# Second cross attention: row sums split between a PSUM bank on VectorE and GpSimd, with one output bank and a shared ring

**Profile.** The page is one execution under the profiler, slowest core; times in us unless marked ns, Lnnn a source line. Parts: engine busy times, 40 slices in busy tenths (PEclk is TensorE's granted clock), DMA queues, the critical chain, the costliest instruction groups (busy, mean ns, idle before and its releaser), DMA issues.

```text
span 3758.9 us, 52556 instructions
## 1 busy us (share of the span) xinstructions
PE 3263.3 (87%) x21028; PEld 1051.4 (28%) x21028; DVE 2913.1 (77%) x3116; ACT 1923.6 (51%) x2219; POOL 1646.1 (44%) x783
## 2 busy tenths in 40 slices
PE   7988888888888889977988899888988899889983
PEld 3421111111111534332222232222322233222332
DVE  5489999999995456758788877878788878888646
ACT  4357777777778554423444444444434444344441
POOL 4210000000000307744676676766766676666780
PEclk7589999999999899988999999999999999999996
DMA  1010000000000000000000000000000000000000
GB/s 57 0 37 1 1 1 1 1 1 1 1 1 1 29 7 0 0 12 1 1 1 1 1 1 1 1 1 1 1 1 1 1 1 1 1 1 1 1 1 6
DMA packets 8033, 16.61 MB, mean 4 GB/s; under 512 B 993, under 2 KB 4322, under 8 KB 7682
## 3 DMA queue, kind: packets, MB, share of 16 engines
q1 hardware_dynamic: 7810, 13.49, 1.1%
HBM read 12.97 MB, written 0.52 MB: 4 GB/s over the span
## 4 chain that ended last, share of the span: by engine, by line
PE 57%; DVE 30%; issue 8%; POOL 2%; ACT 2%; DMA 0%; SPq 0%; DVEq 0%; POOLq 0%; ACTq 0%
PE ps_s L379 20%; PE ps_o L379 16%; PE ps_t L379 10%; PE ps_m L379 10%; DVE arena_a L1104 9%; DVE arena_a L1083 7%; DVE mpart L921 6%; DVE mpart L923 2%; DVE recip L1112 1%; POOL arena_a L1532 1%; DVE mx L1017 1%; DVE arena_e L1120 1%; ACT probs L1262 1%; ACT arena_b L1262 1%; DVE arena_b L1009 0%
## 5 line engine op out<-in xcount | busy, mean ns | idle before, releaser
L1083 DVE TENSOR_REDUCE arena_a<-ps_m 128x2 f32<-128x988 f32 x798 | 943.1, 1182 | 364.5 <-PE ps_m L379 364.5
L1532 POOL TENSOR_TENSOR arena_a<-arena_a,probs 128x1024 f32<-128x1024 f32 x256 | 607.9, 2374 | 429.0 <-ACT probs L1403 427.0
L1403 ACT ACTIVATE probs<-ps_s 128x1024 f32<-128x1024 f32 x408 | 405.2, 1022 | 674.8 <-PE ps_s L379 674.8
L1532 POOL TENSOR_TENSOR arena_a<-arena_a 128x1024 f32<-128x1024 f32 x248 | 663.6, 2676 | 124.6 <-ACT arena_a L1403 106.4
L921 DVE TENSOR_REDUCE mpart<-ps_m 128x2 f32<-128x988 f32 x551 | 650.4, 1180 | 71.5 <-PE ps_m L379 35.6
L379 PE MATMUL ps_s<-arena_b,arena_c 64*128 64x512 f16 x4896 | 664.1, 377 | 0.0
L1403 ACT ACTIVATE arena_a<-ps_s 128x1024 f32<-128x1024 f32 x408 | 403.2, 1020 | 413.5 <-PE ps_s L379 413.5
L1262 ACT ACTIVATE probs<-ps_s 128x1024 f32<-128x1024 f32 x408 | 401.7, 1023 | 145.8 <-PE ps_s L379 144.5
L379 PE MATMUL ps_m<-arena_c,arena_b 64*128 64x494 f16 x1596 | 304.0, 378 | 193.9 <-DVE arena_a L1083 193.3
L1262 ACT ACTIVATE arena_b<-ps_s 128x1024 f32<-128x1024 f32 x408 | 400.0, 1021 | 82.6 <-PE ps_s L379 81.7
L923 DVE TENSOR_REDUCE mpart<-ps_t 128x1 f32<-128x494 f32 x553 | 368.7, 667 | 61.5 <-PE ps_m L379 28.8
(11 more groups left out here) (257 smaller groups left out, 3644.3 us busy)
## 6 DMA issues: line engine op xcount, KB each, us to landing
arena_c<-in_ctx_t SPq DMA_DIRECT2D x4, 816.0 KB, 8.3
arena_e<-in_wq_s SPq DMA_DIRECT2D x1, 1024.0 KB, 4.8
arena_d<-in_qw SPq DMA_DIRECT2D x1, 576.0 KB, 5.0
x<-in_x SPq DMA_DIRECT2D x1, 512.0 KB, 4.2
arena_e<-in_wff SPq DMA_DIRECT2D x1, 512.0 KB, 5.8
arena_d<-in_wo_s SPq DMA_DIRECT2D x1, 512.0 KB, 4.3
arena_d<-in_wq_c SPq DMA_DIRECT2D x1, 512.0 KB, 3.4
arena_d<-in_wo_c SPq DMA_DIRECT2D x1, 512.0 KB, 4.3
```

What stands on the lines that cost most here:

```text
L1083: dve.tensor_reduce(mpart1[:, h % 2, 2 * p:2 * p + 2], pair1(e)[:, :, 0:MW], AX.X, ALU.max).then_inc(sem("m1_free"), 1)
L1403: act.activation(probs1[n % NSLOT1], ps_s[:, n % 2, :], ACT.Exp).then_inc(sem("p1_exp"), 1)
L1532: pool.tensor_tensor(acc, first, probs1[(KT * h + kt) % NSLOT1], ALU.add).then_inc(sem("c_add_g"), 1)
```

**Timings so far.**

| what | value |
|---|---|
| time, median of 3 | 3751.28 us (3738.56 to 3751.36) |
| profiled execution: its own time / its span | 3760.71 us / 3758.9 us |
| TensorE matmul busy | 3263.3 us (87%) |
| VectorE busy | 2913.1 us (77%) |
| ScalarE busy | 1923.6 us (51%) |
| GpSimd busy | 1646.1 us (44%) |
| L1083, VectorE reduces a pair of maxima | 798 times, mean 1182 ns |
| L1104, VectorE adds 1024 columns, both accumulator and slot in `arena_a` | 136 times, mean 2204 ns |
| L1104, VectorE adds 1024 columns, slot in `probs` | 128 times, mean 1650 ns |
| L1532, GpSimd adds 1024 columns, slot in `arena_a` / in `probs` | 248 / 256 times, mean 2676 / 2374 ns |

**Computes.**

```python
def cross_attention(x, context, gamma, ctx_gamma, W_q, W_kv, W_out):
    xq = layer_norm(x, gamma)
    c = layer_norm(context, ctx_gamma)
    q = (xq @ W_q).reshape(B, N, HEADS, DIM_HEAD).transpose(0, 2, 1, 3) * SCALE
    k, v = split(c @ W_kv)                      # 64 columns each
    sim = jnp.einsum('bhid,bjd->bhij', q, k)
    attn = jax.nn.softmax(sim, axis=-1)
    out = jnp.einsum('bhij,bjd->bhid', attn, v)
    return out.transpose(0, 2, 1, 3).reshape(B, N, INNER) @ W_out
```

**Modification.** VectorE's share of the row sums becomes 33 operations on 512 columns per head (the first half of the tiles whose number, from 2 on, isn't a multiple of three), gathered in the PSUM bank `ps_t`. GpSimd takes the other half of those tiles and the whole of the rest, 50 adds per head. VectorE folds the bank into GpSimd's accumulator once per head. The heads share one output bank, `ps_o`, so a head's first product with the values waits for the copy of the head before. The shifts and the sums go through the first bank of `ps_m`, in one order of events with the maxima; ScalarE copies them out, the sums to SBUF, from where VectorE takes the reciprocal in four parts. The first values product of odd heads is put one pair later.

```diff
@@ -103,10 +103,9 @@
 KTS1, PER1 = H * KT, 4 * NCH
 NSLOT1 = 6
 LEAD1 = 6
-EVAC1, SUMS1, RECIP1, TURN1 = 3, 6, (9, 11), 47
-ADDS_V = [1] + list(range(4, KT, 3))
-ADDS_G = [t for t in range(3, KT) if t not in ADDS_V]
-NAV, NAG = len(ADDS_V), len(ADDS_G) + 1
+SUMS1, RECIP1, SCALE1 = 6, (10, 12, 14, 16), (18, 20)
+HALVES1 = [t for t in range(2, KT) if t % 3]
...
+def ring_events1():
+    events = [(max_due1(PER1 * h + p), "max", h, p) for h in range(H) for p in range(PER1)]
+    events += [(max_due1(PER1 * h + PER1 - 1) + 1 if h else 0, "turn", h, 0) for h in range(H)]
+    events += [(KT * (h + 1) + SUMS1, "sums", h, 0) for h in range(H)]
+    return sorted(events, key=lambda e: e[0])
...
+def ring_schedule1():
+    at, e = {}, FIRST1
+    for n in range(0, KTS1, 2):
+        at[n, 0] = at[n, 1] = at[n, 2] = -1
+        for point, due in ((0, n + 0.5), (1, n + 1), (2, n + 2)):
+            if EVENTS1[min(e + (point == 0), len(EVENTS1) - 1)][0] <= due:
+                at[n, point] = e
+                e += 1
+    assert e == len(EVENTS1) - 1, e
+    return at
+RING1 = ring_schedule1()
+def pv_schedule1():
+    at = {n: [m for m in (n - 2, n - 1) if m >= 0] for n in range(0, KTS1 + 2, 2)}
+    for h in range(1, H, 2):
+        n = KT * h + 1
+        at[n].remove(KT * h)
+        at[n + 2].insert(0, KT * h)
+    return at
+PVS1 = pv_schedule1()
...
+def freed1(e):
+    _, kind, h, p = EVENTS1[e]
+    if kind == "max":
+        return "m1_free", PER1 * h + p + 1
+    return ("c_shifted" if kind == "turn" else "c_sum_read"), h + 1
...
-        acc_v1 = [view(arena_a, 3072 + 2 * HALF * i, [2 * HALF]) for i in range(2)]
+        s_raw = view(arena_d, 5632, [HALF])
...
             def turn1(h):
                 pe.wait_ge(sem("m1_final"), h + 1)
-                pe.wait_ge(sem("qc_read"), H)
-                if h >= 2:
-                    pe.wait_ge(sem("c_recip"), 2 * (h - 1))
                 for t in range(NT):
                     f = t // 4
-                    last = mm(obank[h % 2][64 * f:64 * f + 64, (t % 4) * P:(t % 4 + 1) * P], rows1[:, t, :], ident16[:, :])
+                    last = mm(pair_m[64 * f:64 * f + 64, 0, (t % 4) * P:(t % 4 + 1) * P], rows1[:, t, :], ident16[:, :])
                 last.then_inc(sem("c_turned"), 1)
+            def sums1(h):
+                pe.wait_ge(sem("c_fold"), h + 1)
+                for f in range(2):
+                    last = mm(pair_m[64 * f:64 * f + 64, 0, :], ones[:, 0:64], acc_g1[h % 2][:, f * HALF:(f + 1) * HALF])
+                last.then_inc(sem("c_sums"), 1)
+            def ring_event1(e):
+                _, kind, h, p = EVENTS1[e]
+                if e >= 3:
+                    name, count = freed1(e - 3 if e < PER1 else e - 1)
+                    pe.wait_ge(sem(name), count)
+                if kind == "max":
+                    max_pair1(e, h, p)
+                elif kind == "turn":
+                    turn1(h)
+                else:
+                    sums1(h)
...
                 if kt == 0:
-                    pe.wait_ge(sem("c_shifted"), h + 1)
+                    pe.wait_ge(sem("qc_read"), H)
+                    if h:
+                        pe.wait_ge(sem("c_evac"), h)
                 pe.wait_ge(sem("p1_exp"), n + 1)
                 for f in range(2):
-                    last = mm(obank[h % 2][64 * f:64 * f + 64, :], v1[:, kt, :],
+                    last = mm(ps_o[64 * f:64 * f + 64, :], v1[:, kt, :],
                               probs1[n % NSLOT1][:, f * HALF:(f + 1) * HALF], kt == 0, kt == KT - 1)
                 last.then_inc(sem("o1_mm"), 1)
-            def sums1(h):
-                pe.wait_ge(sem("c_add_g"), NAG * (h + 1))
-                pe.wait_ge(sem("c_evac"), h + 1)
-                for f in range(2):
-                    last = mm(obank[h % 2][64 * f:64 * f + 64, :], ones[:, 0:64], acc_g1[h % 2][:, f * HALF:(f + 1) * HALF])
-                last.then_inc(sem("c_sums"), 1)
...
             for n in range(0, KTS1, 2):
                 scores1(n)
-                if issued + 1 < H * PER1 and max_due1(issued + 1) <= n + 0.5:
-                    pair_due1(n + 0.5)
+                if RING1[n, 0] >= 0:
+                    ring_event1(RING1[n, 0])
                 scores1(n + 1)
-                pair_due1(n + 1)
-                for m in (n - 2, n - 1):
-                    if m >= 0:
-                        pv1(m)
-                    h, kt = divmod(m, KT)
-                    if kt == SUMS1 and h >= 1:
-                        sums1(h - 1)
-                pair_due1(n + 2)
-                for m in (n, n + 1):
-                    h, kt = divmod(m, KT)
-                    if kt == TURN1 and h < H - 1:
-                        turn1(h + 1)
-            pv1(KTS1 - 2)
-            pv1(KTS1 - 1)
-            sums1(H - 1)
+                if RING1[n, 1] >= 0:
+                    ring_event1(RING1[n, 1])
+                for m in PVS1[n]:
+                    pv1(m)
+                if RING1[n, 2] >= 0:
+                    ring_event1(RING1[n, 2])
+            for m in PVS1[KTS1]:
+                pv1(m)
+            ring_event1(len(EVENTS1) - 1)
...
-            def add_v(h, kt):
-                i = ADDS_V.index(kt)
+            def add_half1(h, kt):
+                i = HALVES1.index(kt)
                 dve.wait_ge(sem("p1_exp"), KT * h + kt + 1)
-                acc = acc_v1[h % 2]
+                half = probs1[(KT * h + kt) % NSLOT1][:, 0:HALF]
                 if i == 0:
-                    if h >= 2:
-                        dve.wait_ge(sem("c_add_g"), NAG * (h - 1))
-                    first = probs1[KT * h % NSLOT1]
+                    if h:
+                        dve.wait_ge(sem("c_fold"), h)
+                    else:
+                        dve.wait_ge(sem("qc_read"), H)
+                    dve.tensor_copy(ps_t[:, :], half).then_inc(sem("c_add_v"), 1)
                 else:
                     dve.wait_ge(sem("c_add_v"), NAV * h + i)
-                    first = acc
-                dve.tensor_tensor(acc, first, probs1[(KT * h + kt) % NSLOT1], ALU.add).then_inc(sem("c_add_v"), 1)
+                    dve.tensor_tensor(ps_t[:, :], ps_t[:, :], half, ALU.add).then_inc(sem("c_add_v"), 1)
+            def fold1(h):
+                dve.wait_ge(sem("c_add_v"), NAV * (h + 1))
+                dve.wait_ge(sem("c_add_g"), NAG * (h + 1))
+                acc = acc_g1[h % 2][:, 0:HALF]
+                dve.tensor_tensor(acc, ps_t[:, :], acc, ALU.add).then_inc(sem("c_fold"), 1)
             def recip1(h, i):
-                dve.wait_ge(sem("c_sums"), h + 1)
+                dve.wait_ge(sem("c_sum_read"), h + 1)
                 if i == 0 and h:
                     dve.wait_ge(sem("c_o"), h + 1)
-                s = slice(i * HALF // 2, (i + 1) * HALF // 2)
-                dve.reciprocal(recip[:, s], obank[h % 2][:, s]).then_inc(sem("c_recip"), 1)
-            def normalise1(h):
-                dve.wait_ge(sem("c_recip"), 2 * h + 2)
+                s = slice(i * P, (i + 1) * P)
+                dve.reciprocal(recip[:, s], s_raw[:, s]).then_inc(sem("c_recip"), 1)
+            def scale1(h, f):
+                dve.wait_ge(sem("c_recip"), 4 * h + 4)
                 dve.wait_ge(sem("c_evac"), h + 1)
-                for f in range(2):
-                    r, to = slice(64 * f, 64 * f + 64), 64 * (h % 2)
-                    last = dve.tensor_tensor(o1[to:to + 64, h // 2, f * HALF:(f + 1) * HALF], o_raw1[h % 2][r, :], recip[r, :], ALU.mult)
-                last.then_inc(sem("c_o"), 1)
-            for e in range(PER1 + 1):
+                r, to = slice(64 * f, 64 * f + 64), 64 * (h % 2)
+                last = dve.tensor_tensor(o1[to:to + 64, h // 2, f * HALF:(f + 1) * HALF], o_raw1[h % 2][r, :], recip[r, :], ALU.mult)
+                last.then_inc(sem("c_scaled"), 1)
+                if f:
+                    dve.wait_ge(sem("c_scaled"), 2 * h + 2)
+                    dve.sem_inc(sem("c_o"), 1)
+            for e in range(FIRST1):
                 reduce1(e)
-            reduced = PER1 + 1
-            def reduce_due1(at):
-                nonlocal reduced
-                if reduced < H * PER1 and max_due1(reduced) <= at:
-                    reduce1(reduced)
-                    reduced += 1
             for n in range(0, KTS1, 2):
-                if reduced + 1 < H * PER1 and max_due1(reduced + 1) <= n + 0.5:
-                    reduce_due1(n + 0.5)
-                reduce_due1(n + 1)
+                if RING1[n, 0] >= 0:
+                    reduce1(RING1[n, 0])
+                if RING1[n, 1] >= 0:
+                    reduce1(RING1[n, 1])
                 for m in (n - 2, n - 1):
                     h, kt = divmod(m, KT)
-                    if m >= 0 and kt in ADDS_V:
-                        add_v(h, kt)
+                    if m >= 0 and kt in HALVES1:
+                        if kt == HALVES1[0] and h:
+                            fold1(h - 1)
+                        add_half1(h, kt)
```

(160 more changed lines are left out.)

**Estimate beforehand.** TensorE was taken as nearly full, its idle time mostly late reductions, worth at most 200 us; less 20 us for pairs with two halves and 35 to 40 us for ring, reciprocals and products, about 140 us gain: 3610 us, range 3545 to 3680.

**Effect.** Change in run time: -3.9%.

| what | before | after |
|---|---|---|
| time, median of 4 each, measured together | 3745.12 us | 3598.02 us (3590.39 to 3605.86) |
| ratio, 95% interval | | 0.9608 [0.9575, 0.9641] |
| span of the profiled execution | 3758.9 us | 3600.6 us |
| first score of the stage to its last tile's | 1913.0 us | 1777.6 us |

The kernel became 147.1 us faster. The spans of the two profiled executions differ by 158.3 us, but 16.0 us of that lies ahead of the stage, where the programs are nearly the same (the first score of the stage starts at 1728.88 us before and at 1712.91 us after); over all eight profiles of this study that start lies between 1703 and 1729 us, so it is scatter. The stage itself gives 135 us, and what follows its last tile 7 us: there TensorE waited 7.53 us for GpSimd's merge of both parts before.

The account below looks back on a forecast made before the run.

Parts of the forecast that it names:

- What bounds the stage: In the second cross attention TensorE is busy 358.31 of 400 us; the remaining 10% is mostly waiting for VectorE's reductions of maxima.
- That the add is stretched by GpSimd: VectorE's 1024-column add takes 2.37 us in one place and 1.43 us in another, so simultaneous GpSimd adds seem to stretch it.
- That an add with one input in PSUM takes 0.69 us beside GpSimd: The replacement 512-column VectorE adds, from PSUM and SBUF, were put at 0.69 us each.
- That two half adds in a pair are hidden, and that GpSimd keeps up: Two adds make 1.38 us, perhaps 0.15 us wait per pair (20 us in all); GpSimd needs 82 of about 107 us per head.
- The bound of 200 us: TensorE's 10.4% idle time in the stage of some 1930 us is worth at most 200 us.
- The ring's shifts and sums, with the reciprocals and products, as a cost of 35 to 40 us: Shifts and sums hold the maxima's banks until ScalarE copies them; with reciprocals and products, 2 to 2.5 us lost per head.

**Why the prediction was right in its sum, and where its terms were off.**

The forecast was 3610 us, a gain of 140 us on 3751 us; measured were 3598.02 us, a gain of 147.1 us. **The main cause is that VectorE's adds no longer wait for GpSimd's.** With one input in a PSUM bank a 512-column add takes 0.69 us while GpSimd adds; with both inputs in SBUF the same add took 1.18 to 1.67 us and the kernel 3934.86 us. With the old 1024-column adds put back alone the kernel took 3760.63 us, so the new adds are worth 162.6 us. With these old adds and GpSimd's adds cut to one column it took 3610.27 us: GpSimd's presence made the old adds dear, not their length.

- **What bounds the stage.** The prediction had TensorE nearly full and its idle tenth due to a wait for late reductions of the maxima. That held: the wait in 1000 us went from 101.4 to 24.4 us and TensorE's busy share from 89.6% to 95.9%, at the same full granted clock.
- **That the add is stretched by GpSimd.** It was read from two adds of 2.37 and 1.43 us, and it held more strictly than "seems": 239 of the 246 VectorE adds that began while a GpSimd add ran ended 1.08 to 1.09 us after it, whatever their own start. The add of 1.43 us, which was taken for the undisturbed one, had waited too: the 26 that met no GpSimd add took 1.22 to 1.23 us.
- **That an add with one input in PSUM takes 0.69 us beside GpSimd.** This was assumed: the 0.69 us came from eight adds during which GpSimd ran nothing. It held, with a median of 0.69 us for the 470 adds that began while GpSimd added.
- **That two half adds in a pair are hidden, and that GpSimd keeps up.** Both held. Behind 90 of the 127 pairs with two half adds the next pair took 4.16 us against 4.12, not 0.15 us more: 4 us in all, where the prediction put 20. GpSimd was busy for 291.12 of 400 us, and most of its idle time went to waiting for exponentials.
- **The bound of 200 us.** The whole idle time was put down to the long adds: 180 us, after the 20 us above. The adds gave 162.6 us. Another 36.2 us of the same wait came from the reciprocals and the products that scale the output (next step); together they make 198.8 us.
- **The ring's shifts and sums, with the reciprocals and products, as a cost of 35 to 40 us.** The ring is the pair of banks that the maxima go through and that the row shifts and row sums now share. This step fails as it was put, since it adds two things of opposite sign. One output bank and the ring cost 52.1 us (the old adds in the new order, 3760.63 us, against the old order with the reciprocals and products in smaller pieces, 3708.54 us), and taking the shifts and sums off the ring gained 54.2 us in another pair of kernels. But four reciprocals of 0.94 us and two separate products, in gaps of their own, are a gain: 36.2 us, measured with this alone in the kernel before (3708.54 against 3744.73 us). The prediction had not seen that the reciprocals of 1.74 us and the products, behind stretched adds, held TensorE for 2.1 to 2.4 us in one or two pairs of a head before.

In one chain of kernels: -36.2 us for the smaller reciprocals and products, +52.1 for one output bank and the ring, -162.6 for the adds, -146.7 us in all. In these terms the sum came out 7 us from the forecast because errors cancel, which is luck: 17 us too much for the adds (180 against 162.6), 24 us too much for what stood against them (40 where the net of +52.1 and -36.2 is 16).

The chain prices the ring beside stretched adds, and another order of steps could give other prices. Counted by pairs in the traces before and after, the time above 4.12 us a pair rose from 33 to 68 us in the 30 pairs that hold a shift or row sums, and fell from 200 to 31 us in the other 375. So in the changed kernel the ring costs at least 35 us, 2.2 us per head, as waits for long adds have gone from these 30 pairs too: alone about as much as the prediction put for the ring, reciprocals and products together.

What stays open: a single output bank was not tried alone. In the new order no product with the values waited for that bank, and 50 of the 52.1 us lie in the pairs with a shift or row sums, so little is left for it.

**What to carry to other kernels.**

When VectorE and GpSimd both add in SBUF, look for VectorE adds that end a fixed time after a GpSimd instruction ends: they stood still, and more, smaller pieces can stand still more often (here the half adds in SBUF took 1.18 to 1.67 us each, and the kernel was 174 us slower than with the long adds, at most 60 us of it by a lower granted clock). Keep VectorE's running sum in a PSUM bank, if one can be freed at a lower price, so that it has one SBUF input. And an instruction that stands between two reductions which another engine waits for is priced by the gap that it fits in, not by its length: four reciprocals of 0.94 us in four gaps cost less than two of 1.74 us behind an add.

**What the runs showed of the hardware.**

- A VectorE add of two SBUF operands and a GpSimd add take turns, each whole. In the kernel before, 239 of 246 VectorE adds of 1024 columns that began under a GpSimd add ended 1.08 to 1.09 us after it; the other way round, GpSimd's full add takes 2.35 us, and a mean of 3.16 us in the 106 cases where it began under such a VectorE add. That halving the pieces in SBUF would be worse than the long adds (3934.86 against 3760.63 us) was not expected.
- VectorE's reciprocal takes 0.94 us for 128 columns and 1.75 us for 256, more than an add of 512 columns from PSUM (0.69 us).
- The same wait does not always cost the same. Behind a wait of 1.61 us TensorE's granted clock fell to its lower level (1.2 of 2.4 GHz) in six of the seven heads of one kind in the kernel with half adds in SBUF and GpSimd cut to one column, and the pair took 8.50 us; in the changed kernel it stayed at 1.00 behind the same wait, and the pair took 6.85 us. Why it fell in one and not in the other is not shown.
